# Preparing two expert stages inside the stages before them, in a four-stage metaformer kernel

### Which function is being tuned?

```python
# x: 32 images, 64 channels, 32 x 32 pixels
x = x + L0_conv(ln_c(x))           # routed 3x3 convolutions, 8 kernels mixed per image
t = to_tokens(x)                   # 1024 tokens of 64 per image
t = t + L0_ffn(ln_t(t))            # 16 experts, best 2: silu(t @ w1) * (t @ w2) @ w3
x = x + L1_conv(ln_c(from_tokens(t)))   # involution, 7x7
t = to_tokens(x)
t = t + L1_ffn(ln_t(t))            # 8 experts, best 2; inside, once more:
    # xn = (xt - mu) * rsqrt(var + eps); xe = xn * ln_g[e] + ln_b[e]
    # h = gelu(xe @ W1 + b1); y = h @ W2 + b2; out = sum of gate * y
```

### What does the change do?

A class `Head` owns the buffers and semaphores of an expert stage that must live across the barrier. The stage before loads the weights and image 0's rows, centres and normalises image 0, and splits (in F1 also scales) the weights, at chosen steps: in the convolution stage at steps 20 to 31, in the involution stage at its start and in its last four images. The expert stage keeps only the turn and the router of image 0. In F0 the gates of image 0 are moved ahead of the first unit on all engines; in F1 they stay in the first units. The normalisation of image 1 stays in both stages.

```diff
+    def load_weights(self, sp):
+        t = self.tiles
+        for m, tile in enumerate(self.w_in):
+            sp.dma_start(tile[:, :], self.weights[f"w_in{m}"]).then_inc(self.sems["loaded"], 16)
+        sp.dma_start(t["w_out"][:, :, :], self.weights["w_out"]).then_inc(self.sems["loaded"], 16)
...
+    def b1_products(self, pe, bank):
+        nc = self.nc
+        pe.wait_ge(self.sems["loaded"], self.all_loaded())
+        for u in range(self.units):
+            last = nc.tensor.matmul(bank[:, u:u + 1], self.w_in[0][0:64, u * 128:u * 128 + 128],
+                                    self.tiles["ln_shift"][:, u // 2:u // 2 + 1], start=True, stop=True)
+        last.then_inc(self.sems["b1_mm"], 1)
...
+    def split_low(self, dve, m, quarter):
+        t = self.tiles
+        span = slice(quarter * 512, quarter * 512 + 512)
+        dve.wait_ge(self.sems["split_hi"], m + 2)
+        self.nc.vector.tensor_tensor(t[f"w_lo{m}"][:, span], self.w_in[m][:, span], t[f"w_hi{m}"][:, span], ALU.subtract
+                                     ).then_inc(self.sems["split_lo"], 1)
...
# expert stage, POOL
-            if gelu:
-                add_more(0, 0, 0)
-            centre(0, 0)
-            norm(0)
             if gelu:
                 add_more(1, 1, 0)
                 centre(1, 1)
                 norm(1)
+            else:
+                make_gates(0)
# expert stage, DVE
+            for r in range(2):
+                x_low(0, 0, r)
             if gelu:
...
+                row_sums(1, 1, 0)
                 row_squares(1)
+            else:
+                read_logits(0)
+                find_first(0)
+                without_first(0)
+                find_second(0)
+                make_shares(0)
# expert stage, PE
-            pe.wait_ge(loaded, 16 * len(loads))
...
             turn_x(0)
-            pe.wait_ge(split_lo, 1)
             router(0, 0)
-            pe.wait_ge(split_lo, len(splits))
+            if not gelu:
+                turn_gates(0, -1)
# convolution stage, SP; the other engines at steps 24 to 31
+                if t == 20:
+                    sp.wait_ge(out_done[0], 16)
+                    head.load_rows(sp)
+                    head.load_weights(sp)
# convolution stage, DVE
+                if t == 24:
+                    head.row_sums(dve)
+                if t == 25:
+                    head.row_squares(dve)
+                if t == 27:
+                    head.split_gate_low(dve)
+                if 27 < t < 32:
+                    head.split_low(dve, 0, t - 28)
+                    head.split_low(dve, 1, t - 28)
# involution stage, SP
             sp.dma_start(bass.AP(padded.tensor, 0, [[4 * part // 128, 128], [1, 4 * part // 128]]), zeros[:, :]
                          ).then_inc(cleared, 16)
+            head.load_weights(sp)
             sp.wait_ge(cleared, 16)
             store_padded(0, 0, 0)
# involution stage, DVE (left: images still to come)
                     multiply(i, q, k)
+                    if left == 3:
+                        head.scale_weights(dve, range(2 * k, 2 * k + 2))
+                    if left == 1:
+                        head.split_low(dve, 0, k)
+                    if left == 1 and k == 2:
+                        head.row_sums(dve)
+                    if left == 0 and k == 0:
+                        head.row_squares(dve)
+                        head.split_gate_low(dve)
# involution stage, PE
             turn_parts(0, 0)
             t_products(0)
+            head.b1_products(pe, y_bank[:, 0, 0:16])
+            pe.wait_ge(head.sems["b1_ready"], 1)
             over_samples(pe, samples, sample)
```

More of the change, by code:

```diff
@@ L60, in every_other, with __init__, take_weights, all_loaded @@
     return columns.rearrange("p (j e t) -> p j e t", e=2, t=128)[:, :, r, :]
-def moe_stage(nc, name, gelu, x_rows, more_rows, y_dest, gate_rows, weights, samples, semaphores):
+class Head:
+    def __init__(self, nc, ctx, name, gelu, x_rows, more_rows, weights):
+        self.nc, self.ctx, self.name, self.gelu = nc, ctx, name, gelu
+        self.x_rows, self.more_rows, self.weights = x_rows, more_rows, weights
+        self.experts, self.units = (8, 16) if gelu else (16, 16)
+        self.tiles, self.sems = {}, {}
+        names = ["loaded", "filled", "split_hi", "split_lo", "sums", "variances", "norm_step", "centred_ready",
+                 "squared_ready", "normed_ready"]
+        names += ["x_in0", "x_summed", "x_copied", "scaled", "b1_mm", "b1_ready"] if gelu else ["x_ln_in0"]
+        for label in names:
+            self.sems[label] = nc.alloc_semaphore(f"{name}_{label}")
+        n_in = 1 if gelu else 2
+        shapes = [("w_out", [128, self.units, 64], F32), ("gate_in", [128, self.experts], F32),
+                  ("gate_hi", [128, self.experts], F16), ("gate_lo", [128, self.experts], F16),
+                  ("gate_bias", [128, self.experts], F32), ("rank", [128, self.experts], F32),
+                  ("identity", [128, 128], F32), ("consts", [128, 5, 8], F32), ("gates", [128, 16, 8], F32)]
+        shapes += [(f"w_{part}{m}", [128, self.units * 128], F16) for m in range(n_in) for part in ("hi", "lo")]
+        shapes += [(f"row{n}", [128, 8], F32) for n in range(4)] + [(f"rstd{n}", [128, 8], F32) for n in range(6)]
+        shapes += [(f"norm{n}", [128, 512], F32) for n in range(3)]
+        if gelu:
+            shapes += [("ln_gain", [128, self.experts], F32), ("ln_shift", [64, self.experts], F32),
+                       ("b1_in", [128, self.units], F32), ("b1", [128, self.units], F32), ("b2", [128, 4], F32),
+                       ("rows_in0", [128, 512], F32), ("more0", [128, 512], F32), ("x_next", [128, 512], F32),
+                       ("x0", [128, 512], F32)]
+        else:
+            shapes += [("x_ln0", [128, 512], F32)]
+        for label, shape, dt in shapes:
+            self.tiles[label] = ctx.enter_context(nc.sbuf_tensor(f"{name}_{label}", shape, dt))
+    def take_weights(self, ctx):
+        n_in = 1 if self.gelu else 2
+        self.w_in = [ctx.enter_context(self.nc.sbuf_tensor(f"{self.name}_w_in{m}", [128, self.units * 128], F32))
+                     for m in range(n_in)]
+    def load_weights(self, sp):
[3 more added lines that the diff above has]
+        sp.dma_start(t["w_out"][:, :, :], self.weights["w_out"]).then_inc(self.sems["loaded"], 16)
+        for label, source in (("gate_in", "gate"), ("gate_bias", "gate_bias"), ("rank", "rank"), ("identity", "identity")):
+            sp.dma_start(t[label][:, :], self.weights[source]).then_inc(self.sems["loaded"], 16)
+        if self.gelu:
+            for label, source in (("ln_gain", "ln_gain"), ("ln_shift", "ln_shift"), ("b1_in", "b1"), ("b2", "b2")):
+                sp.dma_start(t[label][:, :], self.weights[source]).then_inc(self.sems["loaded"], 16)
+    def all_loaded(self):
+        return 16 * (11 if self.gelu else len(self.w_in) + 5) - (16 if self.gelu else 0)
+    def load_rows(self, sp):
+        t = self.tiles
+        if not self.gelu:
+            sp.dma_start(t["x_ln0"][:, :], self.x_rows[0]).then_inc(self.sems["x_ln_in0"], 16)
+            return
+        sp.dma_start(t["rows_in0"][:, :], self.x_rows[0]).then_inc(self.sems["x_in0"], 16)
+        blocks = self.more_rows[0].rearrange("(b h p k c) -> b h p k c", b=2, h=2, k=2, c=64)
+        slots = t["more0"][:, :].rearrange("p (k b h c) -> p b h k c", k=2, b=2, h=2)
+        for b in range(2):
+            for h in range(2):
+                sp.dma_start(slots[:, b, h], blocks[b, h]).then_inc(self.sems["x_in0"], 16)
+    def fill(self):
+        nc, t = self.nc, self.tiles
+        for n, value in enumerate((-0.5, 0.5, -1.0 / 64, 1.0 / 64, 1e-5)):
+            nc.gpsimd.memset(t["consts"][:, n, :], value).then_inc(self.sems["filled"], 1)
+        nc.gpsimd.memset(t["gates"][:, :, :], 0.0).then_inc(self.sems["filled"], 1)
+    def b1_products(self, pe, bank):
[5 more added lines that the diff above has]
+        last.then_inc(self.sems["b1_mm"], 1)
+    def b1_sum(self, dve, bank):
+        t = self.tiles
+        dve.wait_ge(self.sems["b1_mm"], 1)
+        self.nc.vector.tensor_tensor(t["b1"][:, :], t["b1_in"][:, :], bank, ALU.add).then_inc(self.sems["b1_ready"], 1)
+    def scale_weights(self, dve, those):
+        dve.wait_ge(self.sems["b1_mm"], 1)
+        for e in those:
+            span = self.w_in[0][:, e * 256:e * 256 + 256]
+            self.nc.vector.tensor_scalar(span, span, self.tiles["ln_gain"][:, e:e + 1], None, ALU.mult
+                                         ).then_inc(self.sems["scaled"], 1)
+    def split_high(self, act):
+        t = self.tiles
+        act.wait_ge(self.sems["loaded"], self.all_loaded())
+        self.nc.scalar.activation(t["gate_hi"][:, :], t["gate_in"][:, :], ACT.Copy).then_inc(self.sems["split_hi"], 1)
+        if self.gelu:
+            act.wait_ge(self.sems["scaled"], self.experts)
+        for m, tile in enumerate(self.w_in):
```

(129 more changed lines are left out.)

38 lines of the change are left out of this document (22 added, 16 removed).

### Where does the old version spend its time?

One profiled execution on the slowest core, in us unless ns is written; L12 is line 12 of the kernel. 1 busy time (PEld: TensorE's weight loads), 2 busy tenths in 40 slices (PEclk: granted clock), 3 DMA queues, 4 the chain that ended last, 5 costly groups with the idle time before them and its releaser, 6 DMA issues. The chain is left out here.

```text
span 3650.6 us, 79131 instructions
## 1 busy us (share of the span) xinstructions
PE 3448.2 (94%) x27148; PEld 1394.5 (38%) x27148; DVE 2307.0 (63%) x4213; ACT 1786.3 (49%) x3139; POOL 1687.1 (46%) x1924
## 2 busy tenths in 40 slices
PE   5999879999999999999996999999599999999999
PEld 2444423333333333333332444444233333333333
DVE  4544268888888888888885566665344444444443
ACT  4655334444444444444442222232367666666665
POOL 5543135544544455544453333332455555555553
PEclk9999989999999999999997999999799999999999
DMA  3444344444444444444445677776333444433432
GB/s 104 137 146 130 126 121 103 114 108 110 109 106 111 109 108 109 107 111 109 106 109 104 102 118 120 114 117 99 93 84 87 96 93 96 95 83 82 94 91 56
DMA packets 268886, 385.07 MB, mean 105 GB/s; under 512 B 134272, under 2 KB 158720, under 8 KB 268288
## 3 DMA queue, kind: packets, MB, share of 16 engines
q1 hardware_dynamic: 264064, 373.97, 45.5%
q10 hardware_dynamic: 4608, 8.39, 0.8%
HBM read 326.96 MB, written 55.27 MB: 105 GB/s over the span
## 5 line engine op out<-in xcount | busy, mean ns | idle before, releaser
L353 POOL TENSOR_TENSOR F_total<-F_total,F_weighted 128x512 f32<-128x512 f32 x640 | 813.4, 1271 | 1044.0 <-DVE F_weighted L573 704.0
L714 PE MATMUL F_h_bank<-F_xs,F_w_hi 128*128 128x512 f16 x3072 | 1171.6, 381 | 31.6 <-DVE F_hidden L552 24.2
L715 PE MATMUL F_h_bank<-F_xs,F_w_lo 128*128 128x512 f16 x3072 | 1167.8, 380 | 0.0
L422 ACT ACTIVATE F_silu<-F_h_bank 128x512 f32<-128x512 f32 x1024 | 604.0, 596 | 810.3 <-PE F_h_bank L715 806.5
L725 PE MATMUL F_o_bank<-F_hidden,F_w_out 128*64 128x512 f32 x4096 | 994.7, 606 | 0.8 <-ACT F_hidden L418 0.8
L552 DVE TENSOR_TENSOR F_hidden<-F_silu,F_h_bank 128x512 f32<-128x512 f32 x1024 | 689.5, 684 | 194.7 <-ACT F_silu L422 185.4
L418 ACT ACTIVATE F_hidden<-F_h_bank,F_b 128x512 f32<-128x512 f32 x1024 | 637.4, 685 | 305.0 <-PE F_h_bank L715 301.8
L714 PEld LDWEIGHTS F_h_bank<-F_xs,F_w_hi 128*128 128x128 f16 x3072 | 301.6, 98 | 620.1 <-issue 210.1
L1593 DVE TENSOR_TENSOR C_products<-C_y_bank,C_t 128x512 f32<-128x512 f32 x512 | 318.0, 683 | 227.9 <-PE C_y_bank L1656 227.9
L725 PEld LDWEIGHTS F_o_bank<-F_hidden,F_w_out 128*64 128x64 f32 x4096 | 248.8, 136 | 513.5 <-issue 411.9
L715 PEld LDWEIGHTS F_h_bank<-F_xs,F_w_lo 128*128 128x128 f16 x3072 | 301.1, 98 | 275.7 <-issue 2.7
(11 more groups left out here) (160 smaller groups left out, 3306.5 us busy)
## 6 DMA issues: line engine op xcount, KB each, us to landing
F_gate_bc<-gate_rows SPq DMA_DIRECT2D x768, 256.0 KB, 6.6
C_windows<-padded SPq DMA_DIRECT2D x256, 152.0 KB, 5.8
A_w<-kernels SPq DMA_DIRECT2D x128, 144.0 KB, 3.0
A_x_cm<-in_x SPq DMA_DIRECT2D x64, 128.0 KB, 2.9
A_x_half<-in_x SPq DMA_DIRECT2D x64, 128.0 KB
rows<-A_out SPq DMA_DIRECT2D x32, 256.0 KB, 2.0
F_x_ln<-rows SPq DMA_DIRECT2D x32, 256.0 KB, 11.5
F_x<-rows SPq DMA_DIRECT2D x32, 256.0 KB, 7.2
```

Of the source, the lines that this page charges most:

```text
L353: nc.gpsimd.tensor_tensor(total[:, c, :], total[:, c, :], weighted[:, k % 2, :], ALU.add).then_inc(added, 1)
L422: nc.scalar.activation(silu[:, u % 4, :], h_bank[:, u % 2, :], ACT.Silu).then_inc(silu_ready, 1)
L714: nc.tensor.matmul(dst, w_hi[m][:, w:w + 128], cols, start=True, stop=False)
L715: nc.tensor.matmul(dst, w_lo[m][:, w:w + 128], cols, start=False, stop=True).then_inc(h2_ready if m else h1_ready, 1)
```

### How fast was the old version?

| | us |
|---|---|
| time, median of 3 (lowest, highest) | 3653.26 (3651.13, 3654.31) |
| the profiled execution's own time | 3652.43 |
| its span in the profile | 3650.6 |
| busy: PE, DVE, ACT, POOL | 3448.2 (94%), 2307.0, 1786.3, 1687.1 |
| first instruction of F0 | 449.67 |
| first instruction of the involution stage | 1967.10 |
| first instruction of F1 | 2575.67 |
| PE busy in 400 to 425 us (convolution, near its end) | 25.00 of 25.00 |
| PE busy in 2460 to 2500 us (involution, near its end) | 39.11 of 40.00 |

### What happened to the run time?

Faster: a run takes 1.1% less time than it did.

The changed kernel takes 3610.76 us (median of 4 runs, 3609.70 to 3613.18), against 3652.20 us for the kernel before (median of 4): 41.4 us less, ratio 0.9886 with a 95% interval of 0.9874 to 0.9897.

What follows compares the result with a forecast made beforehand. The prediction took TensorE to bound the kernel, with only its idle time at the two expert stages' starts to win. Its terms, 19 + 18 - 4 - 1 = 32 us less, gave 3621 us, range 3612 to 3633.

Steps and rivals of the forecast that it cites:

- its first one: Both expert stages: TensorE is all but always busy inside each stage, so only its idle time at their starts can be won.
- First expert stage: forecast 19 us: Start of the first expert stage: expert matmuls about 8 us sooner, waits of 4.5 and 7.3 us gone; about 19 us won.
- Second expert stage: forecast 18 us: Start of the second expert stage: image 0's gate chain, behind image 1's normalisation, ends near 2594, not 2612.50; 18 us won.
- Involution stage: forecast 4 us slower: Start of the involution stage: 1.6 MB more loads ahead of the windows, bias products (7 us) in that wait; about 4 us later.
- Convolution stage: forecast 1 us: Convolution stage and last involution images: added copies and subtractions fall into idle time of ACT and DVE; 1 us allowed.

Runs made afterwards that it cites:

- run 54: Not a run label: part of "both run 54,296 matmuls and weight loads", a count for the kernel before and the one with only the first expert stage prepared.

### Why was the prediction right in direction and too small?

The changed kernel took 3610.76 us against 3652.20, 41.4 us less; forecast were 32 us less, 3621 us with a range of 3612 to 3633. The main cause of the 41.4 us is the one forecast: TensorE's idle time at the start of both expert stages went, and with it, in the first, a stretch at low clock: the stages got 23.3 and 18.4 us shorter. Each half of the change was run alone: the preparation of the first expert stage gave 19.6 us of kernel time, that of the second one 23.1 us. On top come about 7 us that have nothing to do with what the change is for, and the two stages that took in the work lost some 3 to 4 us each.

The step of the prediction that failed is its first one: that all that the change can win is TensorE's idle time at the start of the two expert stages, as TensorE is all but always busy inside each stage. Inside the involution stage TensorE lost 7.6 us in four gaps, and the change took them away. Without these the kernel would have come in at about 3618 us, inside the range (an estimate: 3610.76 + 7.6). Two more terms were off and all but cancelled, which is luck: the first expert stage gave 4.3 us more than forecast, and the convolution stage cost 4.2 us more.

**First expert stage: forecast 19 us, measured 23.3.** The forecast said that the first expert matmul starts 8 us sooner and that the 11.8 us of waits behind it go. Both were near: it starts 9.2 us sooner, as TensorE waits 5.8 us for the gates of image 0 made ahead and not some 7, and 2.4 us of waits are left, 9.4 less. The term left out is TensorE's clock. Before, TensorE worked and waited by turns in the first image; its stretches of 5 us around and after the first expert matmul (at 468.69 us), with their length, PE's busy time (and matmuls), the granted clock as a share of 2.4 GHz, the share of the transfers and GB/s, were:

```profile
464.67:469.67 5.00, 0.98 (x3) 0.50 0.00 0
469.67:474.67 5.00, 5.00 (x17) 0.69 0.00 0
474.67:479.67 5.00, 0.69 (x3) 0.99 0.00 0
479.67:484.67 5.00, 4.65 (x15) 0.66 0.06 16
484.67:489.67 5.00, 2.95 (x14) 1.00 0.97 230
489.67:494.67 5.00, 1.77 (x4) 0.52 1.03 228
494.67:499.67 5.00, 5.00 (x22) 0.80 1.06 233
```

Busy time times the missing share of the clock, an estimate of what the low clock costs, is 5.5 us in these seven rows (0.49 + 1.55 + 0.01 + 1.58 + 0 + 0.85 + 1.0), and 1.3 us (5.00 x 0.26) after the change, where the clock rises from 1.2 to 2.4 GHz once, in the first 5 us of the expert matmuls, and stands at 1.00 in the 20 us behind. That gives 4.2 of the 4.7 us by which 9.2 and 9.4 fall short of 23.3. Making the gates of image 0 ahead of the units (the groups of expert matmuls, one for each slice of hidden columns), which costs 6.2 us at the start, is what bought this: with the gates put back among the first units the stage took 8.0 us longer, with 10.4 us of waits behind the first expert matmul instead of 1.8, and the clock down to 0.50.

**Second expert stage: forecast 18 us, measured 18.4.** The first expert matmul moved by 21.6 us (from 25.3 to 3.7 us into the stage), but the gates of image 0 stand behind the normalisation of image 1, which stayed in the stage. They came 18.2 us sooner relative to the stage's start (36.8 to 18.6 us into it). Following the chain and not the earliest matmul was the right step.

**Involution stage: forecast 4 us slower, measured 6.2 us faster.** The forecast counted early loads and 7 us of bias products (16 small matmuls that correct the second expert stage's bias) against TensorE's wait for the first windows. That cost was sized fairly. The first window matmul came 1.6 us later in the stage, by the bias products and not by late windows; and against the kernel before without its gaps (598.1 and 599.7 us in the two runs told below) the changed stage of 602.4 us is 2.7 to 4.3 us longer. What the forecast missed is that the kernel before lost 7.6 us in this stage in four gaps that its trace puts down to nothing (`issue`), and that the change removes them by accident. With 32 small useless matmuls added to TensorE's program at the start of this stage in the kernel before, and nothing of the change, the gaps were gone and the kernel took 3643.96 us instead of 3651.56; with as many useless matmuls placed a stage earlier, 1,500 us ahead of the gaps, 0.3 us of the gaps was left and it took 3644.56. So it is where TensorE's code lies, not what the change does in the stage. This term, which the forecast did not have, is the largest part of the miss.

What ties the gaps to the loading of code is their place and their end. The page of the profile before lists an instruction queue q8 with 116 packets and 1.90 MB, 16.4 KB each. It keeps step with TensorE's program: from packet to packet TensorE ran about 245 matmuls and weight loads in the first expert stage, 25.7 us apart, and about 260 in the involution stage, 6.5 us apart. In the kernel before, and in the one where only the first expert stage is prepared, there are seven gaps of 1.08 to 3.51 us, and each of them ended 1.5 to 2.0 us after a packet of this queue had ended. Three of them stand at almost the same place in both kernels, one window matmul apart; both run 54,296 matmuls and weight loads in all. The longest one began at 2506.83 us, 0.25 us before its packet did. The size of these packets agrees with the Trainium skill, "Runtime: NRT & Kernel Launch", section "Instruction fetch mechanics": code streams in blocks of 16 KiB as the sequencer goes. It also calls the cost of crossing from one block to the next mostly hidden. That agrees with most blocks of this trace, but not with all: the four gaps that go with a block last 1.3 to 2.7 us each in one layout, and in another there is none; here the measurement decides.

What stays open is why 64 instructions matter. The gaps came only in code of this stage that runs once, and with other transfers under way when the block was read (shares of 47% to 100% in those 2 us); blocks took 1.6 to 1.8 us now and then in the kernels without gaps too. Which instruction stands at a block's edge, or how late a block is asked for, was not measured.

**Convolution stage: forecast 1 us, measured 5.2 us.** About 3.6 us are the change's. The 2.8 MB of early loads went out in one burst and held back the convolution weights of the next image (the last of them took 7.1 us to land, where 3.0 is the median of the run), and TensorE stood 2.56 us, until 0.09 us after that landing. With the same loads spread over four steps that gap was gone, and the stage from its first store to its end took 339.0 us instead of 342.1, with 338.5 before. The forecast's 1 us was for copies and subtractions in the idle time of ACT and DVE; what they cost is under the scatter of 1.8 us between kernels whose stage is equal here. The burst of transfers was the term that was missed. The other 1.6 us arose in the first 110 us, ahead of anything changed, and differ from profile to profile in the same way.

Sum by stages: 5.2 - 23.3 - 6.2 - 18.4 = -42.7 us of span, forecast 1 - 19 + 4 - 18 = -32. The range of 3612 to 3633 us missed 3610.76 because the gaps of 7.6 us were in no term; the clock (4.2 us) and the burst (about 3 us) were in none either, and they nearly cancel.

### What carries over to other kernels?

Work that readies a stage can go under the stage before it at small cost where TensorE bounds that stage (here some 3 to 4 us for each, against 23.3 and 18.4 us won); count what stays in front (here the gates, and the second image's normalisation), and count TensorE's clock in every stretch where it would otherwise work and wait by turns. Spread early loads over several steps where the host stage itself waits for small loads on the same queue: in one burst they cost about 3 us here. Before a few microseconds are put down to a change, list the gaps without a releaser in both traces, since adding useless matmuls alone made this kernel 7 us faster.

### What was not expected of the hardware?

- Where its code lies can stop TensorE in straight code: gaps of 1.33, 2.11, 1.43 and 2.71 us in the middle of runs of equal matmuls, each ending 2 us or less after a 16 KB packet of the instruction queue had ended. With only the first expert stage prepared, the same stage had gaps of 1.08, 2.98 and 3.51 us, each one matmul behind the place of an earlier one, again 7.6 us in sum; with 64 more of TensorE's instructions ahead, 0 to 0.3 us.
- The same label `issue` also covered a wait for data: the gap of 2.56 us in the convolution stage ended 0.09 us after the last convolution weights had landed, and went when the loads were spread.
- TensorE's 16 bias products (float32, one column each) took 6.98 us at a granted clock of 0.50, about as long as 16 of the float16 matmuls of 512 columns do at that clock (one every 0.43 us), in a place that looked free and was 1.6 us too short for them.
